# Two small steps of a fused attention and mixture-of-experts layer, made by VectorE behind its third maximum in place of GpSimd

## The chip, the cores and the metric

The kernel runs on one core of one Trainium2 chip. The metric is the device time of one execution in microseconds (us), as the median of the runs shown. The core's engines run their own instruction queues and meet at semaphores: TensorE (PE; its weight loads are shown as PEld), VectorE (DVE), ScalarE (ACT), GpSimd (POOL) and SyncE (SP), which here only issues DMAs.

## What is computed

16 batches of 256 tokens with 128 features go through a local cross attention (16 heads of 8 features, a window of 65 keys, rotary embedding) and a top-2 mixture of 8 experts with limited capacity, each with a residual:

```python
x = x + _L0_xattn_ref(_layernorm(x), ctx_1024, ctx_1024, ...)
x = x + _L0_ffn_ref(_layernorm(x), router_w, w1, w2)
...
# of _L0_ffn_ref, with xf the normalised rows x.reshape(-1, H):
k_probs, k_idx = jax.lax.top_k(probs, K)                  # K = 2
buf = zeros((E, capacity, H)).at[flat_e, slot].add(dispatched)
h = silu(einsum('ech,ehf->ecf', buf, w1))
out_buf = einsum('ecf,efh->ech', h, w2)
combined = sum(pair_out * k_probs, axis=1)
return combined.reshape(B, T, H) + x                      # x: the normalised rows again
```

So the output is x1 + n(x1) + the experts' part, where x1 is the result of the attention with its residual and n(x1) its normalised rows. The kernel calls x1 + n(x1) `base`.

## The kernel before

The first stage runs over the batches in software-pipelined steps k = -4 to 17: six steps written out, four rounds of a loop of two steps, eight steps written out (`steps`). In step k the engines work on several batches at once. TensorE makes the scores of batch k by key and of batch k + 1 by query in eight units; VectorE takes the maxima of batch k + 1 (`maximum` 0 to 7, one per unit); the query and key projections, their rotation (`rope`) and split into three bf16 parts are for batch k + 3; the input's normalisation (`norm1`) is for batch k + 4. The attention's result x1 of batch k - 1 is made late in step k (L1187), its statistics after it (`norm2`).

For batch j = k - 2, step k does this: VectorE normalises x1 into `rows` (`normalise_result`, L1019). Each token has two rows, one for each chosen expert, made of 128 features, a weight and a number (columns DIM and DIM + 1). GpSimd makes `base` (L1430) and moves the numbers on by the tokens of two batches (L1433), as `rows` is double-buffered and the numbers are kept from batch j - 2. VectorE and TensorE route the tokens (`route`, from L1070 to the `index` at L1111). At the end of its step GpSimd adds the rows into the experts' queues in HBM with four indirect DMAs (`rows_out`, L1394; called scatters here). SyncE stores `base` as the first part of the output (L408).

The order on each engine is written by hand:

- GpSimd in step k: base and numbers of batch k - 2, sum of the rotated halves `qk` (L1450), `rest` (L1453), the third part (L1456), each handing to ScalarE's parts (L863, L867); `rstd2` (L1460); the four scatters, with `rstd1` (L1382) between the third and the fourth. In steps 16 and 17 `base` comes after the scatters, and the numbers for batch 15 are made in step 16, between its second and third scatter.
- VectorE in step k: maximum 1, `norm1` part 0, the two normalisations of x1, maximum 2, `norm1` part 1, maximum 3, `context` (L1032, L1036), the maxima's parts (L954, L957), the router's start, maximum 4, the rotation of q, maximum 5, `norm1` part 3 (L985), the rotation of k (L1047), maximum 6, the rest of the router, maximum 7, x1.
- SyncE in step k: the last pack of the batch before (L376, L378), six writes of the new parts to HBM (L358, L363), which wait for the third part; the maxima (L388); then, after the landing of the writes, packs, inputs and stores.

The second stage takes the experts one after another. SyncE loads the weights (L452, L453) and the rows of the queue (L435 to L439), for expert 0 after all scatters have landed; TensorE transposes them (L703) after ten warm-up multiplications, which fill the wait and start at the landing of batch 14's scatters. ScalarE (L886, L887, L879) and VectorE (L1211, L1213, L1204) split weights and rows into two parts for the matmuls (all made in the helper at L479), and GpSimd adds the results to the output by indirect DMAs of 128 rows (L1494).

Of the kernel before, what the change touches and what calls it, by code (L numbers as in the profile page):

```python
# [31 lines left out]
ALU = mybir.AluOpType  # L32
# [4 lines left out]
BATCHES = 16  # L37
TOKENS = 256
CONTEXT = 1601
DIM = 128  # L40
# [3 lines left out]
TILES = TOKENS // P  # L44
# [41 lines left out]
def build(nc, x, ctx_in, weights, col_bias, row_bias, consts, consts16, q_rows, k_rows, w1, w2, out):  # L86
# [16 lines left out]
    with es:  # L103
# [23 lines left out]
        tag_step = sb("tag_step", [P, 2, TILES])  # L127
# [120 lines left out]
        def apart(eng, name):  # L248


            eng.sem_inc(S[name], 1)

        def on(batch):

            return not isinstance(batch, int) or 0 <= batch < BATCHES
# [675 lines left out]
        def _(dve):  # L931
# [78 lines left out]
            def normalise_result(k, par, pair, t):  # L1010
# [3 lines left out]
                if t == 0:  # L1014
# [4 lines left out]
                v.tensor_scalar(rows[par][:, 0, t, 0:DIM], x1[par][:, t, :], mv2[:, t, 0:1], rstd2[:, t:t + 1],  # L1019
                                ALU.subtract, ALU.mult).then_inc(S["xn2_s"], 1)  # L1020

            def context(k):

                j = k - 1
                if not on(j):
                    return
                sums = [m[:].rearrange("p (h c) -> p h c", c=32) for m in (m0, m1)]
                for t in range(TILES):
                    after(dve, "ct_mm", 2, j, t + 1)
                    if t == 0:  # L1030
                        after(dve, "norm_s", 2, j - 1)
                    v.reciprocal(recip[t][:], sums[t][:, :, HD]).then_inc(S["rec_s"], 1)  # L1032
                after(dve, "ctxt_mm", 1, j - 1)
                for t in range(TILES):
                    after(dve, "rec_s", 2, j, t + 1)
                    v.tensor_tensor(ctxn[:, t, :].rearrange("p (h c) -> p h c", c=HD), sums[t][:, :, 0:HD],  # L1036
                                    recip[t][:].unsqueeze(2).to_broadcast([P, HEADS, HD]), ALU.mult
                                    ).then_inc(S["norm_s"], 1)
# [107 lines left out]
            def body(k, par, pair):  # L1146
# [3 lines left out]
                normalise_result(k, par, pair, 0)  # L1150
                normalise_result(k, par, pair, 1)
                maximum(k + 1, other, 2)
                norm1(k, par, 1)
                maximum(k + 1, other, 3)
                context(k)
# [211 lines left out]
        def _(pool):  # L1367
# [13 lines left out]
                    after(pool, "xn1_s", 2, j - 1)  # L1381
                    g.tensor_tensor(rstd1[:], var1[:], half_neg[:], ALU.pow).then_inc(S["rstd1_s"], 1)  # L1382

            def rows_out(k, par, between):

                j = k - 2
                pool.wait_ge(S["init_out"], 16 * EXPERTS)
# [5 lines left out]
                for n in range(2 * TILES):  # L1393
# [2 lines left out]
                                         ).then_inc(S[f"scattered{par}"], 16)  # L1396
                    if n == 2:
                        scale_of_input(k + 5)
                    if n == 1 and isinstance(k, int) and k == BATCHES:
                        pool.wait_ge(S[f"scattered{1 - par}"], (BATCHES // 2 - 1) * 2 * TILES * 16)  # L1400
                        between(1 - par)

            def start():
                for n in range(2):
# [19 lines left out]
                pool.wait_ge(S["tags_set"], 6)  # L1424

            def body(k, par, pair):
                last_steps = isinstance(k, int) and k >= BATCHES

                def base_of_output():
                    g.tensor_tensor(base[par][:], x1[par][:], rows[par][:, 0, :, 0:DIM], ALU.add).then_inc(S["base_s"], 1)  # L1430

                def token_numbers(p):
                    g.tensor_tensor(rows[p][:, :, :, DIM + 1], rows[p][:, :, :, DIM + 1], tag_step[:], ALU.add  # L1433
                                    ).then_inc(S["tok_s"], 1)
                if on(k - 2):
                    after(pool, "xn2_s", 2, k - 2)
                    apart(pool, "past_pool")
                    if not last_steps:
                        base_of_output()
                    if not last_steps or k == BATCHES:  # L1440
                        token_numbers(par)
                if isinstance(k, int) and k == FIRST:
                    scale_of_input(k + 4)
                    start()
# [14 lines left out]
                    after(pool, "xn2_s", 2, k - 2)  # L1459
                    g.tensor_tensor(rstd2[:], var2[:], half_neg[:], ALU.pow).then_inc(S["rstd2_s"], 1)  # L1460
                if on(k - 2):
                    rows_out(k, par, token_numbers)
                else:
                    scale_of_input(k + 5)
                if last_steps and on(k - 2):
                    base_of_output()
            steps(pool, body)


# [104 lines left out]
```

## Time and profile before

| | |
|---|---|
| median of 3 runs | 526.91 us |
| lowest, highest | 524.63, 527.01 us |
| the profiled execution | 527.64 us |
| its span, first to last instruction | 525.7 us |
| mean granted TensorE clock | 0.91 of full speed |
| busy: PE, DVE, ACT, POOL | 78%, 68%, 50%, 64% of the span |

The rows further down come from this one profiled execution. Times are in us from the start of the span. An instruction's row in the timeline has its start, its duration, engine, source line, operation, the tiles it writes and reads, and in brackets how long the engine idled before it and what ended that. "SPq" is a DMA issue on SyncE's queue: its duration is that of the issue. On GpSimd a row can begin while the instruction before it is still at work, so that its duration includes that wait.

### The profile page before, as it was taken

The numbers are of one execution on the slowest core, as the hardware profiler recorded it, in microseconds if no ns is written. First come the engines' busy times: TensorE is split into PE (matmuls) and PEld (weight loads), VectorE is DVE, ScalarE is ACT, GpSimd is POOL, SyncE is SP. The second block draws the span as 40 slices with busy tenths as digits, with TensorE's granted clock in tenths as the row PEclk, the third lists the DMA queues.
The fourth block names the chain that finished last, engine by engine and source line by source line (L and its number), as shares of the span: only waits on it lengthen the run. The fifth ranks groups of instructions, "written<-read, shape, count | busy, mean of one in ns | idle before, by whom it ended". The sixth has DMA issues, their size and how long they took to land.

```text
span 525.7 us, 16353 instructions
## 1 busy us (share of the span) xinstructions
PE 411.3 (78%) x5659; PEld 324.6 (62%) x5659; DVE 359.8 (68%) x1106; ACT 262.8 (50%) x587; POOL 337.1 (64%) x282
## 2 busy tenths in 40 slices
PE   3453699988988999999887863789999999999500
PEld 2242476766767777777676752378878778877400
DVE  4785377878888899998785752167787687677310
ACT  1111355455655556655554631188878669668000
POOL 7442023377677887777774488205688888888882
PEclk9767789999999999999998975889999999999855
DMA  8986896578778878788896243623655565533341
GB/s 187 237 204 167 207 242 165 165 169 197 169 174 173 193 178 208 174 187 165 179 175 140 40 53 41 172 74 74 121 107 89 84 126 76 88 37 31 35 36 15
DMA packets 89046, 70.32 MB, mean 134 GB/s; under 512 B 8992, under 2 KB 75808, under 8 KB 88480
## 3 DMA queue, kind: packets, MB, share of 16 engines
q1 hardware_dynamic: 68208, 60.09, 44.5%
q0 software_dynamic: 20784, 9.53, 19.5%
q8 instruction: 31, 0.51, 0.4%
q14 instruction: 23, 0.19, 0.1%
HBM read 38.85 MB, written 30.74 MB: 132 GB/s over the span
## 4 chain that ended last, share of the span: by engine, by line
SPq 26%; PE 19%; DMA 15%; issue 15%; POOL 14%; ACT 7%; DVE 3%; DVEq 0%; POOLq 0%; ACTq 0%
PE bank L479 16%; DMA k_scratch<-parts 7%; POOL out L1494 6%; SPq L378 6%; POOL queues L1394 5%; SPq L376 5%; SPq L358 5%; SPq L363 3%; DMA k_pack<-k_scratch 3%; ACT hidp L918 3%; ACT hid L914 2%; DMA q_pack<-maxT 2%; PE bank L703 1%; SPq L388 1%; DMA out<-ys,row_token 1%
## 5 line engine op out<-in xcount | busy, mean ns | idle before, releaser
L1494 POOL DMA_INDIRECT out<-ys,row_token x80 | 129.4, 1617 | 53.7 <-issue 50.4
L943 DVE TENSOR_REDUCE maxima<-bank 128x4 f32<-128x512 f32 x128 | 87.5, 686 | 43.5 <-PE bank L479 40.5
L1394 POOL DMA_INDIRECT queues<-rows,index x64 | 100.3, 1567 | 16.7 <-issue 16.2
L806 ACT ACTIVATE probs<-bank 128x512 f32<-128x512 f32 x128 | 76.4, 597 | 56.3 <-PE bank L479 55.6
L1342 DVE TENSOR_TENSOR hidp<-hid,hidp 128x512 fp32r<-128x512 f32 (+1 forms) x96 | 57.3, 603 | 26.7 <-ACT hidp L918 25.6
L479 PE MATMUL bank<-k_pack,q_pack 128*64 128x128 bf16 x1024 | 54.9, 233 | 19.8 <-DMA k_pack<-k_scratch 19.5
L479 PE MATMUL bank<-q_pack,k_pack 128*128 128x64 bf16 x1024 | 53.1, 196 | 17.4 <-DMA q_pack<-maxT 17.1
L479 PE MATMUL bank<-xTp,w1p 128*128 128x512 f32 (+1 forms) x288 | 63.6, 371 | 2.8 <-DVE xTp L1204 2.8
L479 PE MATMUL bank<-hidp,w2p 128*128 128x512 f32 (+1 forms) x288 | 62.2, 365 | 0.0
L479 PE MATMUL bank<-probs,v_sb 128*32 128x64 f32 x2048 | 55.9, 226 | 5.8 <-ACT csb L813 3.7
L914 ACT ACTIVATE hid<-bank 128x512 f32<-128x512 f32 (+1 forms) x96 | 54.2, 564 | 10.7 <-PE bank L479 10.5
L479 PEld LDWEIGHTS bank<-q_pack,k_pack 128*128 128x128 bf16 x1024 | 37.7, 99 | 30.7 <-DMA q_pack<-maxT 18.6
L479 PEld LDWEIGHTS bank<-xTp,w1p 128*128 128x128 f32 x288 | 48.7, 194 | 10.8 <-DVE xTp L1204 3.4
L918 ACT ACTIVATE hidp<-bank 128x512 fp32r<-128x512 f32 (+1 forms) x96 | 54.6, 568 | 0.0
L479 PEld LDWEIGHTS bank<-k_pack,q_pack 128*64 128x64 bf16 x1024 | 34.0, 113 | 28.4 <-issue 9.1
L479 PEld LDWEIGHTS bank<-hidp,w2p 128*128 128x128 f32 x288 | 46.9, 189 | 7.2
L1450 POOL TENSOR_TENSOR qk<-straight,turned 128x512 f32<-128x512 f32 x16 | 22.3, 1393 | 39.9 <-DVE turned L1047 22.4
L479 PEld LDWEIGHTS bank<-probs,v_sb 128*32 128x32 f32 x2048 | 35.4, 110 | 18.7 <-issue 11.8
L479 PE MATMUL bank<-xcT,wts 128*128 128x256 f32 x128 | 40.8, 451 | 5.7 <-ACT xcT L837 5.7
L1382 POOL TENSOR_TENSOR rstd<-var,half_neg 128x2 f32<-128x2 f32 x16 | 16.4, 1023 | 26.7 <-DVE var L980 26.7
L479 PEld LDWEIGHTS bank<-xcT,wts 128*128 128x128 f32 x128 | 25.0, 215 | 11.8 <-issue 5.6
L820 ACT COPY maxT<-bank 32x128 bf16<-32x128 bf16 x32 | 8.2, 255 | 43.3 <-PE bank L581 43.3
(148 smaller groups left out, 720.9 us busy)
## 6 DMA issues: line engine op xcount, KB each, us to landing
k_pack<-k_scratch SPq DMA_DIRECT2D x64, 192.0 KB, 4.0
q_pack<-q_scratch SPq DMA_DIRECT2D x64, 128.0 KB, 3.2
queues<-empty SPq DMA_DIRECT2D x8, 682.5 KB, 7.3
xs<-queues SPq DMA_DIRECT2D x7, 650.0 KB
q_scratch<-parts SPq DMA_DIRECT2D x16, 192.0 KB
k_scratch<-parts SPq DMA_DIRECT2D x16, 192.0 KB
xin<-in_x SPq DMA_DIRECT2D x16, 128.0 KB, 3.1
cin<-in_ctx SPq DMA_DIRECT2D x16, 128.0 KB, 3.5
```

What stands on the lines that cost most here:

```text
L358: sp.dma_start(to[:, at:at + times, :], parts[:, part, 0, :].unsqueeze(1).to_broadcast([P, times, TOKENS])).then_inc(S["scr_w"], 16)
L376: sp.dma_start(q_pack[par][0:MASK_ROW, hs, :].rearrange("p h t -> p (h t)"), scr_q[par, :, cs]).then_inc(S[f"packed{quarter}"], 16)
L378: sp.dma_start(k_pack[par][0:FLAG_ROW, :, hs, :].rearrange("p v h t -> p v (h t)"), scr_k[par, :, cs].unsqueeze(1).to_broadcast([FLAG_ROW, ...
L479: return nc.tensor.matmul(o, l, r, start=start, stop=stop)
L806: nc.scalar.activation(probs[u % 2][:], bb[u % 2][:], ACT.Exp).then_inc(S["prob_s"], 1)
L914: nc.scalar.activation(hid[s][:, f, 0:CHUNKS[c]], up[f][:, 0:CHUNKS[c]], ACT.Silu).then_inc(S["silu_s"], 1)
L918: nc.scalar.activation(hidp[s][:, 0, f, 0:CHUNKS[c]], up[f][:, 0:CHUNKS[c]], ACT.Silu).then_inc(S["h_hi"], 1)
L943: v.reduce_max(maxima[par][:, 4 * hg:4 * hg + 4, i2], ab[u % 2][:].rearrange("p (h c) -> p h c", c=P), AX).then_inc(S["max_s"], 1)
L1342: v.tensor_tensor(hidp[s][:, 1, f, 0:CHUNKS[c]], hid[s][:, f, 0:CHUNKS[c]], hidp[s][:, 0, f, 0:CHUNKS[c]].bitcast(F32), ALU.subtract).then ...
L1394: g.indirect_dma_start(queues, bass.IndirectOffsetOnAxis(ap=index[par][:, n:n + 1], axis=0), rows[par][:, n // TILES, n % TILES, :], None, ...
L1450: g.tensor_tensor(qk[:], straight[:], turned[:], ALU.add).then_inc(S["qk_s"], 1)
L1494: g.indirect_dma_start(out, bass.IndirectOffsetOnAxis(ap=row_token[par][0:n, t:t + 1], axis=0), ys[c][0:n, col // P, :], None, compute_op= ...
```

## The change

VectorE makes `base` and the new numbers in every step, behind its maximum 2 (in steps without maxima, behind its normalisations); GpSimd makes neither. With that the exception for the last steps goes, and with it GpSimd's wait, in step 16, for the scatters of batch 13. The buffers, the shapes and the semaphores that tell of the two results are the same.

```diff
+            def base_and_tags(k, par):
+                j = k - 2
+                if not on(j):
+                    return
+                dve.wait_ge(S["tags_set"], 6)
+                v.tensor_tensor(rows[par][:, :, :, DIM + 1], rows[par][:, :, :, DIM + 1], tag_step[:], ALU.add
+                                ).then_inc(S["tok_s"], 1)
+                after(dve, "xn2_s", 2, j)
+                v.tensor_tensor(base[par][:], x1[par][:], rows[par][:, 0, :, 0:DIM], ALU.add).then_inc(S["base_s"], 1)
...
                 normalise_result(k, par, pair, 0)
                 normalise_result(k, par, pair, 1)
                 maximum(k + 1, other, 2)
+                base_and_tags(k, par)
                 norm1(k, par, 1)
...
-                    if n == 1 and isinstance(k, int) and k == BATCHES:
-                        pool.wait_ge(S[f"scattered{1 - par}"], (BATCHES // 2 - 1) * 2 * TILES * 16)
-                        between(1 - par)
...
-                def base_of_output():
-                    g.tensor_tensor(base[par][:], x1[par][:], rows[par][:, 0, :, 0:DIM], ALU.add).then_inc(S["base_s"], 1)
-
-                def token_numbers(p):
-                    g.tensor_tensor(rows[p][:, :, :, DIM + 1], rows[p][:, :, :, DIM + 1], tag_step[:], ALU.add
-                                    ).then_inc(S["tok_s"], 1)
-                if on(k - 2):
-                    after(pool, "xn2_s", 2, k - 2)
-                    apart(pool, "past_pool")
-                    if not last_steps:
-                        base_of_output()
-                    if not last_steps or k == BATCHES:
-                        token_numbers(par)
...
-                if last_steps and on(k - 2):
-                    base_of_output()
```

## Rows read from the trace of the kernel before

**Rows 1.** Page, part 4: the chain that ended last, shares by engine.

```profile
SPq 26%; PE 19%; DMA 15%; issue 15%; POOL 14%; ACT 7%; DVE 3%; DVEq 0%; POOLq 0%; ACTq 0%
```

**Rows 2.** Timeline of one step's end: GpSimd's third part, SyncE's last pack and writes.

```profile
218.87 1.16 POOL L1456 TENSOR_TENSOR parts<-rest,parts 128x512 bf16<-128x512 f32 x1 [0.73 <-ACT parts L867]
219.54 0.58 SPq L378 DMA_DIRECT2D k_pack<-k_scratch  x1
220.51 2.53 SPq L358 DMA_DIRECT2D q_scratch<-parts  x3
```

**Rows 3.** Timeline of step 9: first scatter, maximum 2, scores, maximum 5, input's normalisation.

```profile
205.31 1.59 POOL L1394 DMA_INDIRECT queues<-rows,index  x1 [0.22 <-issue]
205.75 0.68 DVE L943 TENSOR_REDUCE maxima<-bank 128x4 f32<-128x512 f32 x1
...
208.77 0.41 PE L479 MATMUL bank<-k_pack,q_pack 128*64 128x128 bf16 x8
...
212.21 0.69 DVE L943 TENSOR_REDUCE maxima<-bank 128x4 f32<-128x512 f32 x1 [0.78 <-issue]
212.81 1.17 DVE L985 TENSOR_SCALAR xn<-xin,mv,rstd 128x128 f32<-128x128 f32 x2
```

**Rows 4.** Chain of work from 313 us: start, us, what (a DMA until landing).

```profile
313.02 3.19 DMA queues<-rows,index
...
333.89 3.81 DMA xs<-queues
...
339.80 5.49 PE bank L479 x12
```

**Rows 5.** Timeline of GpSimd: scatters of batches 14 and 15; then of results.

```profile
322.03 1.55 POOL L1394 DMA_INDIRECT queues<-rows,index  x1 [0.30 <-issue]
...
324.45 1.57 POOL L1394 DMA_INDIRECT queues<-rows,index  x1 [0.16 <-issue]
...
330.03 1.54 POOL L1394 DMA_INDIRECT queues<-rows,index  x1 [0.30 <-issue]
...
359.51 1.55 POOL L1494 DMA_INDIRECT out<-ys,row_token  x1 [27.23 <-issue]
...
396.68 2.04 POOL L1494 DMA_INDIRECT out<-ys,row_token  x1 [0.30 <-issue]
```

**Rows 6.** Single lines: count, duration ns least/median/most, first and last start, shapes.

```profile
L1430 POOL TENSOR_TENSOR base<-x,rows x16: 682/1264/1283, 95.0 to 331.0; 128x256 f32<-128x256 f32 x16
...
L1187 DVE TENSOR_TENSOR x<-xres,bank x16: 406/407/422, 85.4 to 313.7; 128x256 f32<-128x256 f32 x16
...
L1079 DVE TENSOR_TENSOR diff<-top x16: 136/149/551, 96.3 to 320.1; 128x2 f32<-128x2 f32 x16
```

**Rows 7.** Timeline around 130 us: a scatter and VectorE's difference beside it.

```profile
129.58 1.59 POOL L1394 DMA_INDIRECT queues<-rows,index  x1 [0.19 <-issue]
...
130.08 0.55 DVE L1079 TENSOR_TENSOR diff<-top 128x2 f32<-128x2 f32 x1
```

**Rows 8.** Timeline of step 14: the maxima's second part and TensorE's transpose of it.

```profile
290.06 0.62 DVE L957 SCALAR_TENSOR_TENSOR max_parts<-maxima,max_parts 128x16 bf16<-128x16 f32 x1
...
290.82 0.22 PE L581 MATMUL bank<-cst,max_parts 128*32 128x128 bf16 x1 [0.63 <-DVE max_parts L957]
```

**Rows 9.** DMA issues by line: count, KB each, median us from issue to landing.

```profile
w1raw<-in_w SPq DMA_DIRECT2D x8, 256.0 KB, 2.8
```

**Rows 10.** Timeline of TensorE: warm-up, first transposes, matmuls of expert 0's second chunk.

```profile
325.43 10.52 PE L479 MATMUL bank<-wts 128*128 128x512 f32 x20 [4.40 <-DMA queues<-rows,index]
337.74 0.66 PE L703 MATMUL bank<-cst,xs 128*128 128x128 f32 x4 [1.79 <-DMA xs<-queues]
...
347.49 3.04 PE L479 MATMUL bank<-xTp,w1p 128*128 128x512 f32 x12 [1.40 <-DVE xTp L1204]
```

**Rows 11.** Stretches: us, busy PE, PEld, DVE, ACT, POOL, granted clock, DMA share, GB/s.

```profile
338.00:340.00 2.00, 0.60 (x5) 0.36 (x4) 1.58 (x3) 0.59 (x1) 0.00 (x0) 0.77 0.53 132
...
346.00:348.00 2.00, 0.60 (x3) 0.47 (x3) 0.90 (x2) 1.88 (x4) 0.00 (x0) 1.00 0.00 0
```

More of the change, by code:

```diff
@@ L1382, in scale_of_input, with rows_out @@
                     g.tensor_tensor(rstd1[:], var1[:], half_neg[:], ALU.pow).then_inc(S["rstd1_s"], 1)
-            def rows_out(k, par, between):
+            def rows_out(k, par):
                 j = k - 2
@@ L1426, in body @@
             def body(k, par, pair):
-                last_steps = isinstance(k, int) and k >= BATCHES
-                def base_of_output():
-                    g.tensor_tensor(base[par][:], x1[par][:], rows[par][:, 0, :, 0:DIM], ALU.add).then_inc(S["base_s"], 1)
-                def token_numbers(p):
-                    g.tensor_tensor(rows[p][:, :, :, DIM + 1], rows[p][:, :, :, DIM + 1], tag_step[:], ALU.add
-                                    ).then_inc(S["tok_s"], 1)
-                if on(k - 2):
-                    after(pool, "xn2_s", 2, k - 2)
-                    apart(pool, "past_pool")
-                    if not last_steps:
-                        base_of_output()
-                    if not last_steps or k == BATCHES:
-                        token_numbers(par)
                 if isinstance(k, int) and k == FIRST:
@@ L1461, in body @@
                 if on(k - 2):
-                    rows_out(k, par, token_numbers)
+                    rows_out(k, par)
                 else:
                     scale_of_input(k + 5)
-                if last_steps and on(k - 2):
-                    base_of_output()
             steps(pool, body)
```

## The prediction

> **What bounds the kernel now.** I read the page's chain of work first: a quarter of it is SyncE's DMA issuing and 15% is DMA landing, more than any compute engine has but TensorE with 19% [rows 1]. So the first question is which queue turns over in the loop over batches, and not which engine is busiest.
>
> In that loop (about 90 to 265 us) the reader should see in the timeline of one step that SyncE hardly stops. The last pack of a batch is issued at 219.54 for 0.58 us, so it is out at 220.12; the writes of the next batch's parts begin at 220.51, after a gap that the queue needs anyway to count its waits. What these writes also wait for, GpSimd's third part, had ended at 218.87 + 1.16 = 220.03 [rows 2]. Thus GpSimd's end of the step is early, if only by a tenth: the turn of SyncE and its DMAs sets the step, and GpSimd and VectorE follow it. VectorE stands idle 0.78 us before its maximum 5 [rows 3].
>
> From 313 us on, when the attention pipeline drains, the chain is another: scatter on GpSimd, landing, the last sum, then SyncE, then the load of expert 0's rows, then TensorE [rows 4]. In the experts GpSimd waits 27.23 us for the first result; from the second expert on it scatters 70 row blocks one after another, 0.30 us apart [rows 5]. So what the experts' start gains, the end gains: the phase behind it is shifted, not shortened.
>
> **The change, part by part.**
>
> *The two operations on VectorE.* Sixteen sums of 128x256 fp32, both inputs in SBUF. The trace has no such instruction there; the nearest is x1, the same size with one input in PSUM: 0.41 us. The numbers are 128x4; the nearest is the 128x2 difference at 0.15 us [rows 6]. I take 0.41 + 0.15 = 0.56 us a step. On top of this comes what GpSimd holds. The difference at 130.08 took 0.55 instead of 0.15, beside a scatter that had begun at 129.58 [rows 7]: it ended 1.05 us after that began. So a scatter can hold a two-input VectorE operation back until about 1.05 us after its start, and the bounds of the pair are 0.56 and about 0.56 + 0.7 = 1.26 us. The slot, behind maximum 2, opens at 206.43 in the step shown, 1.12 us behind the start of a scatter at 205.31 and before the next one, and I take 0.56. What hides it: 0.78 us of idle time before maximum 5, and smaller gaps ahead of it [rows 3]. The work in between (maximum 3 and 4, the context, the router's start) comes up to 0.56 us later; TensorE begins the scores that need maximum 3 at 208.77 [rows 3], later than that. If the cover were gone, 0.56 us in some 12 steps would be 6.7 us. In the loop the sum is 0.
>
> *A rule weighed.* In the Trainium skill, SBUF — State Buffer, section "Who interferes with whom", a VectorE operation with two SBUF inputs contends with GpSimd operations that read SBUF, while a tensor-tensor is inferred to leave the descriptor writing of a GpSimd DMA alone. The row at 130.08 [rows 7] speaks against the second half. By the page the pair would never be held in its slot, and the hold on the last scatters that I count below as 0.25 us would be 0.
>
> *GpSimd freed in the loop.* The sum takes 0.68 us there at the least, 1.26 as recorded because it queues behind a scatter [rows 6]. While it ran, VectorE's two normalisations of the input took 1.17 us from 212.81 [rows 3], for 2 x 0.34 where nothing holds them. So in the later steps the rotation, and GpSimd behind it, come about 0.4 us earlier. This is worth nothing: SyncE is what is late, and it does not wait for them [rows 2]. SyncE's own order doesn't change; it has to wait for the sum before it stores the output, but that stands near the end of its turn, and the sum comes half a step earlier than now. The scatters' wait for the numbers now points at VectorE, which has them most of a step ahead. Behind VectorE's new wait, for its own normalised rows, stands the rest of its step, but those rows are finished a whole maximum earlier.
>
> *Step 14.* Here the loop no longer feeds new batches, and GpSimd's sum holds VectorE's second max part at 290.06: 0.62 us instead of 0.17, and TensorE's transpose idles 0.63 us for it [rows 8]. Gain 0.45 us, which the compute chain of the last steps carries on.
>
> *The drain.* The last scatter of batch 14 starts at 322.03, the first of batch 15 at 324.45: 2.42 us, with the sum between them, where two scatters in a row are 1.54 + 0.30 = 1.84 us apart; the row of the later one names nothing else that it waited for [rows 5]. Gain 0.57 us. Behind the last scatter stands the last sum, 0.7 us, and behind its output on SyncE the first expert's two weight loads and then its rows, at 333.89 [rows 4]. In the new kernel that sum is done at about 317.5, so the output and the weights leave some 14 us earlier and SyncE only waits for the landing. Against it: ScalarE's and VectorE's splitting of the weights now falls among the last scatters, and VectorE's two-input operations lengthen a scatter by up to 0.5 us (2.04 instead of 1.54 [rows 5]); bounds 0 and 0.5, I take 0.25, the middle. The last scatter so starts at 330.03 - 0.45 - 0.57 + 0.25 = 329.26; landing took 3.19 us [rows 4], so 332.45, and the rows' load goes out at 332.6, 1.3 us earlier. It took 3.81 us behind two weight loads; a weight load, of about the same size, usually lands in 2.8 [rows 9]. Bounds 2.8 and 3.8, I take 3.1, nearer to that. TensorE's first transpose: 332.6 + 3.1 = 335.7, against 337.74. It can't come before the warm-up matmuls end, now 325.43 + 10.52 = 335.95, then 335.5 [rows 10]. Gain to here 2.0 us, with the bounds 0.9 (scatter held 0.5, landing 3.8) and 2.25 (warm-up).
>
> *The clock.* The granted clock averages 0.77 in 338 to 340 us: it falls from full to half (1.2 GHz) while TensorE idles 1.79 us, transposes, and idles 1.40 us. Some eight microseconds on, the same 1.40 us alone leave it at 1.00 [rows 10, 11]. Without most of the 1.79 us the pause looks like the second. The first twelve expert matmuls then take 3.04 us, as the next twelve do, and not 5.49 [rows 4, 10]: another 2.45 us, all on the way to the first result, since ScalarE and VectorE wait for TensorE there.
>
> **Sum.** Loop 0; to the experts' start -2.0; clock -2.45; together -4.45. The profiled execution took 527.64 us (span 525.7 and 1.9 around it), which would become 523.2; the median of the runs shown is 0.73 lower, so I forecast 526.91 - 4.45 = 522.5, own range 521.3 to 523.7.
>
> **Rivals.**
>
> *The clock falls all the same*: the load lands late in its bounds, the idle time ahead of the transposes stays near 1 us, and TensorE drops in the pause as before. Against it speaks only the comparison of the two pauses above. -2.0 us: 524.9 (with the bounds above, 524.7 to 526.0).
>
> *The change takes nothing off the drain*: VectorE's holds on the scatters eat the 0.57 us, and the load of the rows is as late for reasons of its own, not because of the sum and the weights before it. Then only step 14 remains: 526.5. The Trainium skill, Perfetto Trace Analysis, section "Optimizing Scalar/DVE Operations", warns in this sense: the two engines share an SBUF port, so moving work between them might not help. The rows agree that they hold each other [rows 3, 7], but the sum stands on GpSimd's order, which that sentence leaves aside.
>
> *VectorE becomes the bound of the loop.* Its place is the slot behind maximum 2. The step shown has 0.78 us of idle time before maximum 5, and gets 0.4 back at the normalisation. From a pair of about 1.2 us on, the rotation and GpSimd's parts come later than now, and their margin to SyncE is a tenth of a microsecond [rows 2, 3]. If the pair took what the sum takes on GpSimd, 1.26 us as recorded, and the 0.7 of a hold, 2.0 us, the excess would be 0.8 us, half of it if the smaller gaps take their share: in 10 steps 4 to 8 us, less the 2 of the drain: about 529 to 533. For it speaks how little idle time VectorE has in the loop; against it, that each hold is at most 0.7 us and the slot lies between two of them.
>
> **How the numbers follow.** Forecast 0.48, clock falls 0.28, nothing from the drain 0.13, VectorE bound 0.11. The range leaves out the last case and the far edge of the first: 521.2 to 526.6. Half a per cent is 2.6 us, about what a measurement of this kernel can tell from no change, so faster means below 524.3. That is nearly all of the first case and a fifth of the second, whose size is uncertain by the spread of the runs: 0.53. Within half a per cent: the rest of the second and the third, 0.35; slower 0.12.
>
> **What would show it.** Right: the sum on VectorE at 0.4 us in the slot; a step of the same length, with SyncE's writes starting 0.4 us after the last pack; no sum between the last eight scatters; both weight loads near 318 us; the expert's rows issued near 332.6; a granted clock of 1.00 between warm-up and the 24th expert matmul; the first result's scatter near 355. Wrong: the pair over 1.2 us in the loop; SyncE waiting for GpSimd's third part; longer scatters beside the weights' split; or a clock of 0.5 in the first matmuls, which alone costs the forecast over half its gain.

## The result, and the profile after

The changed kernel's median was 517.18 us in four executions (516.12 to 522.33), beside 526.46 us for the kernel before: ratio 0.9875, 95% interval 0.9829 to 0.9921. That is faster by 9.3 us, and 5.3 us below the forecast time of 522.5. The forecast difference, 4.45 us or a ratio of 0.9916, lies just inside the interval. The ratios and intervals leave out the executions that took over 1.5% longer than the fastest of their kernel, and they are not quotients of the medians beside them. In three later comparisons the same program gave 520.77, 520.29 and 520.11 us, with ratios of 0.9918, 0.988 and 0.9891 (below).

The profiled execution took 516.97 us, with a span of 515.0. The page of after, part 4, the chain's shares by engine, in answer to [rows 1]: GpSimd falls from 14% to 10%, and TensorE rises from 19% to 24%.

```profile
SPq 25%; PE 24%; DMA 15%; issue 14%; POOL 10%; ACT 7%; DVE 4%; DVEq 0%; POOLq 0%; ACTq 0%
```

The list of lines of after, VectorE (line, shapes, count, busy us, mean ns, idle before), in answer to [rows 6]: the pair's durations are 0.418 + 0.154 = 0.57 us a step, and VectorE doesn't idle ahead of it.

```profile
L1031 DVE TENSOR_TENSOR base<-x,rows 128x256 f32<-128x256 f32 x16 | 6.7, 418 | 0.0
L1028 DVE TENSOR_TENSOR rows<-rows,tag_step 128x4 f32<-128x4 f32 x16 | 2.5, 154 | 0.0
```

The timeline of after at the end of the same step as in [rows 2]: GpSimd's third part is done at 219.31, SyncE's last pack at 220.20, and the writes follow 0.39 us later, as before. The turn of SyncE has not moved here. (A gap of 0.37 to 0.60 us stands there too in steps where the third part had ended 1 us or more earlier; the prediction gives it to the counting of waits, but what fills it no row names.) One of the prediction's signs of being wrong, SyncE waiting for the third part, is seen in single steps of both kernels: the writes at 267.90 in the kernel before, and those at 251.55 and 266.51 in after, start 0.10 us behind the third part's end.

```profile
218.15 1.16 POOL L1450 TENSOR_TENSOR parts<-rest,parts 128x512 bf16<-128x512 f32 x1 [0.73 <-ACT parts L867]
...
219.62 0.58 SPq L378 DMA_DIRECT2D k_pack<-k_scratch  x1
220.59 1.22 SPq L358 DMA_DIRECT2D q_scratch<-parts  x1
```

The drain of after, in answer to [rows 4, 5, 10], from the timelines of GpSimd, VectorE, SyncE and TensorE, one after the other:

```profile
315.46 1.55 POOL L1406 DMA_INDIRECT queues<-rows,index  x1 [0.30 <-issue]
317.92 2.08 POOL L1406 DMA_INDIRECT queues<-rows,index  x1 [0.91 <-issue]
324.01 1.54 POOL L1406 DMA_INDIRECT queues<-rows,index  x1 [0.30 <-issue]
349.12 1.54 POOL L1486 DMA_INDIRECT out<-ys,row_token  x1 [23.56 <-issue]
...
316.28 0.16 DVE L1122 TENSOR_TENSOR index<-sums,nowhere 128x4 int32<-128x4 f32 x1
317.27 0.69 DVE L1223 TENSOR_TENSOR w1p<-w1raw,w1p 128x512 fp32r<-128x512 f32 x1 [0.83 <-ACT w2p L887]
317.88 0.68 DVE L1225 TENSOR_TENSOR w2p<-w2raw,w2p 128x512 fp32r<-128x512 f32 x1
...
311.96 0.48 SPq L452 DMA_DIRECT2D w1raw<-in_w  x1
327.52 0.34 SPq L435 DMA_DIRECT2D xs<-queues  x1
...
318.77 11.50 PE L479 MATMUL bank<-wts 128*128 128x512 f32 x20 [3.61 <-DMA queues<-rows,index]
330.18 0.66 PE L703 MATMUL bank<-cst,xs 128*128 128x128 f32 x4
332.23 3.02 PE L479 MATMUL bank<-xTp,w1p 128*128 128x512 f32 x12 [1.40 <-DVE xTp L1216]
```

The weights leave at 311.96, 12.0 us ahead of the last scatter. In the kernel before they left 2.7 us behind it, in front of the rows; its SyncE:

```profile
332.73 0.47 SPq L452 DMA_DIRECT2D w1raw<-in_w  x1
```

Now the rows leave 3.5 us behind the last scatter and meet the end of the warm-up, so that TensorE doesn't pause ahead of its transposes. In the table of windows (the granted clock stands behind GpSimd's busy time, which is 0.00 here) the granted clock stays at its upper level, 2.4 GHz, through the first dozen expert matmuls, 332 to 336 us in after. The kernel before was at 0.77 on average over its transposes [rows 11] and at 0.50, 1.2 GHz, in its first dozen, of which the first line shows a part:

```profile
340.00:342.00 2.00, 2.00 (x5) 1.63 (x6) 0.00 (x0) 0.52 (x2) 0.00 (x0) 0.50 0.95 290
...
332.00:334.00 2.00, 1.77 (x8) 1.46 (x9) 0.18 (x1) 0.77 (x2) 0.00 (x0) 1.00 0.67 187
334.00:336.00 2.00, 1.69 (x10) 1.21 (x8) 1.29 (x2) 1.57 (x4) 0.00 (x0) 1.00 0.86 242
```

So in this execution the drain did what the prediction said, with one of its signs of being wrong beside it: a scatter of 2.08 us next to the split of the weights. Yet the trace holds a second difference: of the 10.67 us between the two profiled executions, 5.9 already stand ahead of batch 12's first scatter (292.34 against 298.22), and 4.8 behind it. Two theories explain that. **D**: the gain is made behind batch 12, by the drain and the clock, and the 5.9 us are scatter between executions. **L**: some 5 us come from the loop.

### The profile page after: what moved, and what is told of

Read it like the earlier page. It is cut to its first block, busy times and chain, and to the rows that moved or that the text cites. A ratio compares the mean times of both kernels' runs of the same rounds, so it can differ in the third digit from the quotient of the medians.

```text
span 515.0 us, 16333 instructions
## 1 busy us (share of the span) xinstructions
PE 409.9 (80%) x5659; PEld 322.7 (63%) x5659; DVE 361.2 (70%) x1138; ACT 261.9 (51%) x587; POOL 322.9 (63%) x250
## 4 chain that ended last, share of the span: by engine, by line
SPq 25%; PE 24%; DMA 15%; issue 14%; POOL 10%; ACT 7%; DVE 4%; DVEq 0%; POOLq 0%; ACTq 0%
PE bank L479 20%; DMA k_scratch<-parts 6%; SPq L378 5%; DMA k_pack<-k_scratch 5%; SPq L376 5%; SPq L358 4%; POOL queues L1406 4%; POOL out L1486 4%; SPq L363 4%; ACT hidp L918 3%; ACT hid L914 3%; DMA q_pack<-maxT 2%; PE bank L703 2%; SPq L388 2%; DMA queues<-rows,index 1%
## 5 line engine op out<-in xcount | busy, mean ns | idle before, releaser
L479 PE MATMUL bank<-xTp,w1p 128*128 128x512 f32 (+1 forms) x288 | 61.1, 361 | 2.8 <-DVE xTp L1216 2.8
L479 PEld LDWEIGHTS bank<-xTp,w1p 128*128 128x128 f32 x288 | 47.0, 188 | 10.2 <-DVE xTp L1216 3.3
L479 PE MATMUL bank<-xcT,wts 128*128 128x256 f32 x128 | 42.6, 466 | 5.4 <-ACT xcT L837 5.4
```

What stands on the lines that cost most here:

```text
L479: return nc.tensor.matmul(o, l, r, start=start, stop=stop)
```

## Where the gain is made: loop or drain

**The loop alone.** VectorE makes the pair in the steps up to 13, GpSimd from step 14 on as in the kernel before. The edit is to the kernel before; of VectorE's new function, otherwise as in the change, the condition is shown:

```diff
+                if not on(j) or not (not (isinstance(k, int) and k >= 14)):
+                    return
...
-                if on(k - 2):
+                if on(k - 2) and isinstance(k, int) and k >= 14:
```

> VectorE makes sum and numbers only up to step 13; from step 14 on GpSimd makes them as in the kernel before. Theory D (the gain sits in the drain, from step 14 on, and in the clock behind it; what the changed kernel's profile gained ahead of that was chance in the landing of loads): 526 us, as before within 0.3%. Theory L (about 5 of the 9 us come from the loop and the last loads, because GpSimd is out of the way there): 521 to 522 us, and the writes of batch 15's parts already start 1 us or more earlier than in the kernel before (267.9).

Measured: 522.79 us, ratio 1.0007 (0.9978 to 1.0035). The loop's part of the change is worth at most 0.22%, 1.2 us.

**The drain alone.** The reverse: GpSimd up to step 13, VectorE from 14 on (`or not (isinstance(k, int) and k >= 14)`).

> The reverse: GpSimd makes sum and numbers up to step 13, VectorE from step 14 on. Theory D: nearly all of the gain, 517 to 518.5 us. Theory L: the part that was worked out for the drain and the clock, about 4.5 us, so 521.5 to 522.5 us.

Measured: 519.63 us, ratio 0.991 (0.9872 to 0.9947): 4.7 us by the ratio, 3.6 by the medians (523.18 before). Neither theory holds as it was written: D expected nearly all of the first 9.3 us here, and L, whose 4.5 us here are about right, expected another 5 from the loop, which gives nothing. The gain sits in the drain, and it is about as large as the forecast; half of the 9.3 us is found in neither part.

**The same programs again.** The changed kernel was run three more times, the kernel before once more.

> The changed kernel once more, unaltered. Theory D (the gain sits behind batch 14's sum: shorter stretch from the scatters to the first expert result, with the clock held; the rest of the 9.3 us of the first comparison is scatter between executions): about 4.5 us under the kernel before, ratio 0.991, and in the trace some 31.2 us from batch 15's first scatter to the first result's scatter, where before has 35.06. Theory L (another 5 us come from steps 10 to 13, because the parts of batch 15 land earlier): 9 us, ratio 0.982, and the first pack of batch 15 again some 3 us earlier than before (272.2 against 275.6, start-up taken off).

> The changed kernel once more, on the same chip as the two above, so that the move of the weights alone can be set against the whole change. Theory D: ratio 0.991 to 0.992, about 4.3 us under before; theory L: 0.982.

> The changed kernel once more, beside the next one on the same chip. Of its three profiles so far, two kept the full clock in the first expert matmuls (no pause ahead of the transposes), one lost it (a pause of 0.67 us, since its warm-up took 10.45 us and not 11.5 to 11.8). Ratio between 0.988 and 0.992; in the trace either no pause and 3.0 us for the first dozen matmuls, or a pause of half a microsecond or more and 4.6 us.

> The kernel before once more, unaltered, for a second profile of it and for its own scatter. Ratio to itself 1.000, with an interval that shows what can be told apart. Theory D: its stretch from batch 12's first scatter to the end is again about 227.5 us (226.1 to 228.5) against 222.3 to 223.3 in the changed kernel, while its time up to batch 12's first scatter varies by 2 to 5 us without any change of the code. Theory L: from the writes of batch 15's parts to batch 12's first scatter it again needs about 30 us, where the kernels with the sum on VectorE in the loop need 25.4 to 26.8.

Measured: the changed kernel 520.77, 520.29 and 520.11 us, beside 525.22, 526.25 and 525.33 for the kernel before: ratios 0.9918 (0.9881 to 0.9956), 0.988 (0.9821 to 0.9939), 0.9891 (0.9846 to 0.9935). The kernel before against itself: 0.9979 (0.9939 to 1.002). The single executions of the kernel before in these comparisons lie between 518.4 and 534.1 us, so a median of three or four of them is not known to much better than 1.5 us (an estimate from a standard deviation of about 2 us). The stages in the profiles, each a difference of starts in the timelines, in us:

| stage | before | before again | after | again | third | fourth | mean change | forecast |
|---|---|---|---|---|---|---|---|---|
| up to batch 12's first scatter | 298.22 | 294.11 | 292.34 | 296.08 | 296.18 | 295.88 | -1.05 | 0 |
| to the last scatter | 31.81 | 31.85 | 31.67 | 31.81 | 31.49 | 31.75 | -0.15 | -0.77 |
| to the issue of the rows | 3.86 | 3.87 | 3.51 | 3.55 | 3.41 | 3.50 | -0.37 | -0.52 |
| to TensorE's first transpose | 3.85 | 3.78 | 2.66 | 3.06 | 2.64 | 2.75 | -1.04 | -0.75 |
| to the first result's scatter | 21.77 | 20.52 | 18.94 | 18.87 | 20.51 | 18.96 | -1.83 | -2.45 |
| to the end | 166.18 | 166.45 | 165.90 | 165.96 | 165.91 | 166.05 | -0.36 | 0 |

The forecast's 0.45 us for step 14 are counted in the second row; as the instruction that they come from stands at 290.06, they could also belong to the first. The first row speaks to the 5.9 us: one program differs from itself by 4.1 us there, and the later three profiles of the changed kernel lie between the two of the kernel before. With the loop alone, which gains nothing, that leaves scatter between executions as the explanation. What repeats stands below it: 226.5 to 227.5 us before, 222.7 to 224.0 after, 3.75 us on the mean.

**Does VectorE have room for more?** Two more sums of the same size in its slot in 12 steps, whose output nothing uses.

```diff
...
                 after(dve, "xn2_s", 2, j)
+                if not (isinstance(k, int) and k >= 14):
+                    after(dve, "idle_s", 2, j - 1)
+                    for n in range(2):
+                        v.tensor_tensor(idle[n][:], x1[par][:], rows[par][:, 0, :, 0:DIM], ALU.add).then_inc(S["idle_s"], 1)
```

> After, with two more sums of the same size behind maximum 2 on VectorE in the steps up to 13 (their output isn't used): the pair becomes 1.4 us instead of 0.56. The prediction's rival put the point from which VectorE binds the loop at about 1.2 us. If that holds, the excess of 0.2 us, or all of the added 0.84 us if there is no other slack, comes back in each of some 10 to 12 steps: 2 to 10 us over after. If VectorE's smaller gaps give way too: no difference to after (ratio to before 0.991), and step lengths of SyncE's writes as in after.

Measured: 520.46 us, ratio 0.9893 (0.9853 to 0.9932), beside 0.9918 for after in the same comparison. The timeline of VectorE in one step of this kernel:

```profile
193.67 0.16 DVE L1029 TENSOR_TENSOR rows<-rows,tag_step 128x4 f32<-128x4 f32 x1
193.74 0.75 DVE L1035 TENSOR_TENSOR idle<-x,rows 128x256 f32<-128x256 f32 x2
194.40 0.42 DVE L1036 TENSOR_TENSOR base<-x,rows 128x256 f32<-128x256 f32 x1
```

Each operation starts while the one before it is still ending, so the reader should not add the durations (1.41 us): from the first start to the last end it is 194.82 - 193.67 = 1.15 us, against 0.49 us for the pair in after (190.77 to 191.25). VectorE works some 0.67 us more in each of 12 steps, and the time doesn't show it. So the pair itself is far from binding, and the rival "VectorE becomes the bound" falls. Its turning point of about 1.2 us is not tested, as this group ends just short of it; nor is the rival's own case of 2.0 us.

## What in the drain makes it

**The early weights, undone.** After, with the weights of expert 0 issued only when all scatters have landed, in front of the rows.

```diff
-            load_weights(0, 0)
             sp.wait_ge(S["xs_cleared"], 2)
             for n in range(2):
                 sp.wait_ge(S[f"scattered{n}"], BATCHES // 2 * 2 * TILES * 16)
+            load_weights(0, 0)
             load_expert(0, 0)
```

> After, with expert 0's two weight loads issued only when all scatters have landed, in front of its rows, as the order of before has it in effect. It undoes the early weights alone; the sum stays on VectorE. The rows' load then leaves 1.16 us (two issues) later, behind half a megabyte, and lands in up to 3.8 us. If the early weights carry the experts' start: TensorE's first transpose comes 0.5 to 1.5 us later than in after, TensorE pauses over 1 us ahead of it, and if the clock falls in that pause another 2.45 us: 3 to 4 us over after (ratio 0.997 to 0.999). If they don't, since the scatters are no longer held by the split and start 0.9 to 1.15 us earlier: within 1 us of after (0.990 to 0.993).

Measured: 524.92 us, ratio 0.9987 (0.9957 to 1.0017). No gain is left by this ratio, although the sum stays on VectorE. SyncE and TensorE in its timelines:

```profile
330.26 0.36 SPq L452 DMA_DIRECT2D w1raw<-in_w  x1
331.21 0.43 SPq L435 DMA_DIRECT2D xs<-queues  x1
...
335.38 0.66 PE L703 MATMUL bank<-cst,xs 128*128 128x128 f32 x4 [1.51 <-DMA xs<-queues]
337.44 3.18 PE L479 MATMUL bank<-xTp,w1p 128*128 128x512 f32 x8 [1.40 <-DVE xTp L1216]
```

From the last scatter (326.89) to the first transpose it takes 8.49 us instead of 6.05 to 6.61 in the four profiles of after; TensorE pauses 1.51 us, and its first eight matmuls alone take longer than twelve in after.

**The early weights alone.** The kernel before, its sums on GpSimd, with one thing moved: the two weight loads go ahead of the wait for the last sum.

```diff
...
+                if isinstance(k, int) and k == LAST - 1:
+                    load_weights(0, 0)
                 if on(k - 2):
                     after(sp, "base_s", 1, k - 2)
...
-            load_weights(0, 0)
             sp.wait_ge(S["xs_cleared"], 2)
```

> The kernel before, sums and numbers on GpSimd, with one thing altered: the two weight loads of expert 0 are issued ahead of the last output, so that they no longer stand in front of the expert's rows on SyncE. Theory W (the change pays by letting the weights go early, and the sum's move as such is worth nothing): the rows leave 1.16 us earlier and land in 2.7 instead of 3.85 us; TensorE starts the experts at the warm-up's end, the clock stays at 1.00, and some 4 us are gained, ratio about 0.992, as the change itself has. Theory S (the sum's move counts too, since the last sum still stands ahead of the last output and between the scatters): 1 to 2 us less than the change, ratio 0.995 to 0.997. If the early weights are worth nothing by themselves: 1.000.

Measured: 521.95 us, ratio 0.995 (0.9917 to 0.9983), beside 0.988 (0.9821 to 0.9939) for the whole change on the same chip. SyncE and TensorE:

```profile
321.49 0.47 SPq L355 DMA_DIRECT2D w1raw<-in_w  x1
331.09 0.34 SPq L449 DMA_DIRECT2D xs<-queues  x1
...
322.48 11.68 PE L480 MATMUL bank<-wts 128*128 128x512 f32 x20 [3.91 <-DMA queues<-rows,index]
334.00 0.60 PE L704 MATMUL bank<-cst,xs 128*128 128x128 f32 x4
336.00 3.02 PE L480 MATMUL bank<-xTp,w1p 128*128 128x512 f32 x12 [1.40 <-DVE xTp L1205]
```

Half a per cent comes without moving the sum at all; its profile from batch 12 on takes 223.6 us, like the changed kernel's. Together with the kernel above: the change can't do without the early weights, which leave early because the last sum no longer stands before them on SyncE, and they are worth 0.2 to 0.8% by themselves. Whether the sum's move as such adds to that, the overlapping intervals of these two don't settle; the next kernel bears on it.

**The sum back on GpSimd, without its result.** After, and GpSimd makes an idle sum of constants at all 16 old places.

```diff
...
+                def idle_sum():
+                    after(pool, "idle_s", 1, k - 3)
+                    g.tensor_tensor(idle[par][:], cst[:, 0:2 * DIM], cst[:, 2 * DIM:4 * DIM], ALU.add).then_inc(S["idle_s"], 1)
+                if on(k - 2):
+                    after(pool, "xn2_s", 2, k - 2)
+                    if not last_steps:
+                        idle_sum()
...
```

> The changed kernel, and GpSimd makes an idle sum of the same size (of constants, into a buffer of its own) where it made the real one before. Its time on GpSimd and its holds on VectorE are back, but nothing waits for it and the first expert's weights still leave early. Theory D: step 14's hold (0.45 us) and 0.6 us between the last scatters come back, 518 to 519 us. Theory L: the loop's part is lost too, 522 us or more.

Measured: 521.41 us, ratio 0.9989 (0.9952 to 1.0026), beside 0.991 (0.9872 to 0.9947) for the drain alone in the same comparison. That is a miss: theory D expected 1 us to come back. By the ratios none of the gain is left, by the medians half of it (519.63 and 523.18 are the other two), although the weights still leave 12.6 us ahead of the last scatter. So the early weights alone don't carry the whole gain: the sum's place counts too. As the drain alone has the gain with GpSimd's sums kept up to step 13, it is the last ones that cost. The timelines of GpSimd, VectorE and TensorE in this kernel:

```profile
316.85 1.54 POOL L1407 DMA_INDIRECT queues<-rows,index  x1 [0.30 <-issue]
317.86 1.33 POOL L1441 TENSOR_TENSOR idle<-cst 128x256 f32<-128x256 f32 x1
320.70 1.56 POOL L1407 DMA_INDIRECT queues<-rows,index  x1 [1.51 <-issue]
...
317.35 0.60 DVE L1113 SCALAR_TENSOR_TENSOR place<-over,place 128x16 f32<-128x16 f32 x1
317.99 0.63 DVE L1116 TENSOR_TENSOR picked<-chosen,place 128x32 f32<-128x32 f32 x1
318.88 0.34 DVE L1123 TENSOR_TENSOR index<-sums,nowhere 128x4 int32<-128x4 f32 x1
...
332.37 0.66 PE L704 MATMUL bank<-cst,xs 128*128 128x128 f32 x4 [1.03 <-DMA xs<-queues]
334.43 4.60 PE L480 MATMUL bank<-xTp,w1p 128*128 128x512 f32 x12 [1.40 <-DVE xTp L1217]
```

The reader should compare the index with the scatter behind it: it is ready at 318.88 + 0.34 = 319.22, and the scatter starts 1.48 us later. In the first profile of after it is 316.44 and 317.92: again 1.48. So the first scatter of batch 15 waits for its index, which comes from VectorE. GpSimd's sum delays it here not by standing in GpSimd's queue, but by holding VectorE: three operations of the routing take 0.60, 0.63 and 0.34 us instead of 0.17, 0.19 and 0.16, together 1.05 us more. From batch 14's last scatter to batch 15's first it takes 3.85 us, where the profiles of after have 1.84 to 2.84; the rows land that much later, the warm-up doesn't, TensorE pauses 1.03 us and the first dozen matmuls take 4.60 us.

The kernel before shows either limit. In its second profile the sum holds VectorE in the same way, GpSimd and then VectorE:

```profile
318.22 1.25 POOL L1430 TENSOR_TENSOR base<-x,rows 128x256 f32<-128x256 f32 x1
320.39 1.56 POOL L1394 DMA_INDIRECT queues<-rows,index  x1 [0.92 <-issue]
...
317.66 0.63 DVE L1104 TENSOR_TENSOR picked<-chosen,place 128x32 f32<-128x32 f32 x1
318.55 0.36 DVE L1111 TENSOR_TENSOR index<-sums,nowhere 128x4 int32<-128x4 f32 x1
```

In the first, which the prediction read, the index was long ready, and the scatter at 324.45 follows the end of the sum at 324.30:

```profile
323.04 1.26 POOL L1430 TENSOR_TENSOR base<-x,rows 128x256 f32<-128x256 f32 x1
...
322.14 0.16 DVE L1111 TENSOR_TENSOR index<-sums,nowhere 128x4 int32<-128x4 f32 x1
```

The Trainium skill, SBUF — State Buffer, section "Who interferes with whom", says that a VectorE operation with two SBUF inputs contends with a GpSimd operation that reads SBUF; the held rows of this kernel and of the second profile agree.

**The split of the weights behind the scatters.** After, with VectorE's split of expert 0's weights put off until all scatters have landed.

```diff
+            dve.wait_ge(S["scattered1"], BATCHES // 2 * 2 * TILES * 16)
             rest_of_weights(0, 0)
```

> After, with VectorE's splitting of expert 0's weights put off until all scatters have landed. If the split is what held batch 15's first scatter (2.08 us, and 2.46 us between it and the one ahead of it), that gap falls to about 1.84 us and the last scatter starts 0.6 to 1.2 us earlier, counted from batch 14's last. Theory 1: the expert's rows then also come earlier, but TensorE still does its warm-up matmuls until 330.3, so the experts' start and the time stay as in after (ratio to before 0.991). Rival 2: the scatters' end sets the start, and another 0.6 to 1.2 us are gained (ratio 0.989). Rival 3: the split, now behind the landing, is late for the first expert matmuls, and 0.5 to 1.5 us are lost.

Measured: 522.69 us, ratio 0.9968 (0.993 to 1.0006). Batch 15's first scatter took 1.56 us (2.08, 1.69, 1.56 and 1.67 in the profiles of after), but from the scatter ahead of it to its start it still took 2.57 us, for it is the index that sets that. The split was done 1.5 us ahead of the first transpose, so it wasn't late; yet TensorE paused 0.51 us and its clock fell. The kernel gained nothing, and whether it lost something isn't told apart from after (0.9918, to 0.9956).

## The clock

Three kernels change only the number of warm-up multiplications (`range(10)` in front of the transposes): the kernel before with twelve, after with eight, after with eleven.

> The kernel before with twelve warm-up multiplications in place of ten, so that TensorE no longer idles 1.79 us ahead of the first transposes. If the pause there is what drops the clock: granted clock 1.00 in the first expert matmuls, 12 of them in 3.0 us and not 5.5, and 523.5 to 524.5 us. If the clock falls for another reason: 526 to 527 us.

> After, with eight warm-up matmul pairs instead of ten. The rows land as before, so TensorE's first transpose comes at the same time, but TensorE now pauses some 2 us ahead of it. If the held clock is a part of the gain: the granted clock falls behind that pause, the first twelve expert matmuls take 4.6 to 5.5 us instead of 3.0, and 1.6 to 2.9 us are lost to after (ratio 0.995 to 0.998). If the clock is no part of it, or the pause does not matter: as after (0.991 to 0.992).

> After, with eleven warm-up matmul pairs instead of ten. If the changed kernel's own scatter comes in part from the clock that falls when the warm-up ends before the rows land, a pair more covers even a short warm-up: no pause, a granted clock of 1.00 and 3.0 us for the first dozen, in every execution; where the warm-up was already long enough it costs 0.55 to 1.1 us. By the profiles so far (a third of the executions lose 1.6 us): between 0.5 us faster and 0.5 us slower than after, so not to be told apart in time, but in the trace. If the pause isn't what lowers the clock, it falls here too.

Measured: before with twelve 521.99 us, ratio 0.9989 (0.9954 to 1.0024); after with eight 522.16 us, 0.9925 (0.989 to 0.9961); after with eleven 521.91 us, 0.9926 (0.989 to 0.9963). None of them is told apart from its neighbour by its time, so the losses and gains expected in time are not shown; after stood at 0.988 beside the kernel with eight and at 0.9891 beside the one with eleven. TensorE's timelines tell more, and there, in the one profile that each has, the expectations on the pause and the clock came true: after with eight, after with eleven, and the third profile of after.

```profile
323.42 8.76 PE L479 MATMUL bank<-wts 128*128 128x512 f32 x16 [3.61 <-DMA queues<-rows,index]
334.42 0.66 PE L703 MATMUL bank<-cst,xs 128*128 128x128 f32 x4 [2.24 <-DMA xs<-queues]
336.48 4.62 PE L479 MATMUL bank<-xTp,w1p 128*128 128x512 f32 x12 [1.40 <-DVE xTp L1216]
```

```profile
324.12 11.35 PE L479 MATMUL bank<-wts 128*128 128x512 f32 x22 [3.33 <-DMA queues<-rows,index]
335.39 0.66 PE L703 MATMUL bank<-cst,xs 128*128 128x128 f32 x4
337.45 3.01 PE L479 MATMUL bank<-xTp,w1p 128*128 128x512 f32 x12 [1.40 <-DVE xTp L1216]
```

```profile
322.60 10.45 PE L479 MATMUL bank<-wts 128*128 128x512 f32 x20 [3.25 <-DMA queues<-rows,index]
333.72 0.66 PE L703 MATMUL bank<-cst,xs 128*128 128x128 f32 x4 [0.67 <-DMA xs<-queues]
335.77 4.60 PE L479 MATMUL bank<-xTp,w1p 128*128 128x512 f32 x12 [1.40 <-DVE xTp L1216]
```

In this third profile the windows show the granted clock falling behind the pause (336 to 338 us):

```profile
336.00:338.00 2.00, 2.00 (x6) 1.58 (x6) 0.00 (x0) 0.79 (x2) 0.00 (x0) 0.52 0.93 274
```

All 16 profiles of this study go one way. In eight, TensorE idled 0.07 us or less between warm-up and transposes, and the first dozen took 3.01 to 3.06 us: after, again and fourth, the drain alone, the early weights alone, the tripled sum, and the kernels with eleven and with twelve. In eight it paused 0.51 to 2.77 us there, and the dozen took 4.60 to 5.49 us. So the pause decides, and the clock's term is a matter of single executions: the same 20 warm-up matmuls took 10.29 to 11.82 us from one execution of after to the next, and with 10.45 us they were over before the rows landed. (With 10.29, in the fourth profile, they ended just as the rows landed, since batch 15's first scatter had followed after only 1.84 us.) The clock itself makes them uneven: it is granted at 0.50, 1.2 GHz, in the first microseconds of the warm-up (319 to 321 us in after), the matmuls take 1.06 us each until it rises and 0.59 us from then on. In the first profile of after the first seven took longer than 0.59 us, in the third the first four. The granted clock shows it at the same place of the warm-up (after, then its third profile):

```profile
322.00:324.00 2.00, 2.00 (x3) 0.67 (x2) 0.00 (x0) 0.00 (x0) 1.54 (x1) 0.50 0.38 33
...
326.00:328.00 2.00, 2.00 (x6) 0.95 (x5) 0.00 (x0) 0.00 (x0) 1.70 (x2) 1.00 0.50 36
```

With twelve warm-ups in the kernel before the clock held, but the warm-up, 13.47 us long, ended at 337.32, 0.5 us behind the landing of the rows, which here took 4.4 us.

## Why the prediction was right or wrong

**The time was wrong, by its last step: the base and the range.** The difference was nearly right, 5.2 us on the mean of the three later comparisons against 4.45. But the step from the difference to a time took 526.91, a median of three, as the base, and a range of 521.3 to 523.7 that holds the bounds of the terms and next to nothing for the scatter of a median of few executions. In the three later comparisons the kernel before had 525.22, 526.25 and 525.33, 525.6 on the mean; 525.6 - 4.45 = 521.15, and the changed kernel averages 520.4 there. Its first four executions, 517.18, were a low draw, 3.2 us under its later medians: the one profiled came to batch 12's first scatter at 292.34, 3.5 to 3.8 us sooner than the later three, in a stretch where the change does nothing that repeats. That the difference came out so near is in part luck, for two of its terms were wrong, as follows. (The lower bound of 0.9 us for the gain to the experts' start is a slip as well: the prediction's own terms, 0.25 us more of hold and 3.81 us for the landing, give 1.1.)

**The pair on VectorE and the loop**: right. 0.57 us where 0.56 was forecast, at most 1.2 us of effect from the loop. The cover given, 0.78 us of idle time and 0.4 back at the normalisation, was enough for a group of 1.15 us; whether it is larger isn't shown.

**Step 14, -0.45**: wrong. The 0.62 us of [rows 8] was an event of one execution. In the second profile of the kernel before the same line (L957) took 0.18 us in step 14, and in none of the other 15 profiles was it held there. A single held instruction isn't a property of the kernel.

**No sum between the scatters, -0.57**: right for the one execution it was read from, wrong as a term of the kernel. There the index was ready at 322.30 and the sum came last. But the step read "the row of the later one names nothing else that it waited for" as if it waited for nothing else. It waits for the index: it starts 1.48 us behind it in 12 of the 16 profiles, and in the other four the scatter before or GpSimd's sum came later still. The 2.42 us from scatter to scatter (3.18 in the second profile) became 2.46, 2.84, 2.84 and 1.84, and from batch 12's first scatter to the last one 0.15 us were gained instead of 0.77. What the sum costs there it costs in part through VectorE, whose index it holds, and through the pause that TensorE then makes; the kernel with the sum put back shows both.

**The hold on the last scatters, 0.25**: in its bounds. The first one took 0 to 0.5 us more. The rule weighed there, that a VectorE tensor-tensor is inferred to leave the descriptor writing of a GpSimd DMA alone (the Trainium skill, SBUF — State Buffer, "Who interferes with whom"), is spoken against by the row of 2.08 us: the scatter starts at 317.92 while the second operation of the split, 317.88 to 318.56, is running, and without the split it took 1.56. Overlap as such doesn't do it: in the third profile the split begins at 322.74, 0.64 us behind the scatter's start, and the scatter took 1.56.

**The rows' load**: right. Issued 0.37 us sooner behind the last scatter (0.52 forecast), landing 2.64 to 3.06 us later, partly under the warm-up (3.1 taken, 2.8 to 3.8 as bounds). The late-weights kernel and the one with the early weights alone show that it hangs on the weights, as the prediction had it.

**The clock, -2.45**: right mechanism, mis-sized as a fixed term. Where it holds against the kernel before with 5.49 us it brings 2.8 us, as the second group of transposes too runs at the upper clock (0.60 instead of 1.00 us). But the kernel before lost only 1.6 us in its second profile, and one in four profiles of the changed kernel lost that too: 1.83 us on the mean. "The clock falls again" was written as a rival to the forecast; it is the other outcome of the same program, and which of the two comes changes from one execution to the next with the length of the warm-up and the wait for batch 15's first scatter.

**The rivals**: VectorE as the bound fell for a pair of this size (loop alone, tripled sum). "Nothing off the drain" fell (drain alone). Open is how the gain divides between the early weights and the sum's absence from GpSimd, and 1.5 us, the difference between 5.2 us in the medians and 3.75 in the stages: the table's first row has 1.05 of it, with a scatter of 4 us. No kernel here beats the changed one beyond its interval.

## What to carry to other kernels

Look for what stands between two phases on the issuing queue: here a sum of 0.7 us ran on an engine off the critical turn in the loop, but at the end a store behind it held back the loads of the next phase, and issuing these two loads ahead of it gave half a per cent by itself. Ask also whom an operation holds on another engine: put back without any use for its result, the same sum took away half or more of the gain. Ahead of a forecast of half a per cent, learn the scatter of the base first, from several executions and if possible two profiles: a held instruction or a fallen clock in one trace may be an event, not a cost. And a row that names no releaser has not been shown to wait for nothing.

## What the runs showed of the hardware

A pause of 0.51 to 0.67 us between 10.45 us of dense matmuls and four transposes, followed by 1.40 us of idle time, was enough for TensorE's granted clock to fall to 1.2 GHz (two profiles), while transposes and 1.40 us alone left it at 2.4 GHz; longer pauses, up to 2.77 us, did the same as the short ones, in 16 of 16 profiles. Twenty matmuls of one shape took 10.29 to 11.82 us behind an idle stretch, as the first four to seven of them ran longer, up to the rise of the granted clock from 1.2 to 2.4 GHz. GpSimd's 128x256 sum (1.25 to 1.33 us with its wait) stretched VectorE's two-input operations of only 128x16, 128x32 and 128x4 from 0.17 to 0.60, from 0.19 to 0.63 and from 0.16 to 0.36 us. An indirect DMA on GpSimd that started while a two-input VectorE operation of 128x512 was running took up to 2.08 us instead of 1.56, and 1.56 where that operation began 0.64 us later than it. It started 1.48 us behind the last write of its index, to a hundredth, in 12 of 16 profiles; what fills that time no row names.
